# Layer-norm scale and shift as columns, scores in four quadrants, projections in the unit banks, and exponentials with their own shift and sum

## The chip, the cores and the metric

The kernel runs on the 8 cores of one Trainium2 chip. Each core does 16 of the 128 graphs with the same program and exchanges nothing with the others. The metric is the device time of the slowest core, in microseconds.

## What is computed

One transformer layer on 128 graphs of 64 nodes, hidden width 512, 8 heads of 64, feed-forward width 2048, all in fp32:

```python
nx = _layernorm(x, ln1_g, ln1_b)
q = (nx @ Wq + bq).reshape(B, S, HEADS, HEAD_DIM)      # k, v likewise
scores = jnp.einsum('bqhd,bkhd->bhqk', q, k) / np.sqrt(HEAD_DIM)
scores = jnp.where(adj_mask[:, None, :, :], scores, NEG)
attn = jax.nn.softmax(scores, axis=-1)
out = jnp.einsum('bhqk,bkhd->bqhd', attn, v).reshape(B, S, H)
x = x + out @ Wo + bo
nx = _layernorm(x, ln2_g, ln2_b)
return x + jax.nn.gelu(nx @ W1 + b1, approximate=False) @ W2 + b2
```

## The kernel before

A core has 1024 tokens: 2 tiles of 512 (TILES, TOK), each of 4 subs of 128 tokens (SL; 8 subs in all, SUBS), and a sub holds two graphs (GS). The order of each engine's work is written out by hand, and the engines meet at semaphores that count.

**Split products.** Each large operand is cut into a high part in fp32r (on ScalarE, `cut_hi`, or for h on VectorE) and the low rest (POOL's or VectorE's `cut_lo`, 'raw minus hi'). `three` (L797 to L802) then does three products of 128x512 for one of full precision. A *unit* is one 128x512 block of v, q or k in a bank of `ps_unit` and consists of 12 such products; so do a `project_out`, a `hidden` block and a `down` block (3 for each of 4 subs).

**The way of a sub.** `row_stats` and `mean_and_variance` on VectorE, rstd by a power on POOL (`norm_power`), `centre` and `normalise` on VectorE (with the layer norm's scale and shift as rows over all partitions), `turn` on PE (four transposes), `out_zT` on ScalarE (high part) and `lo_zT` on VectorE. `ln1_g` and `ln1_b` are spread over the partitions at the start by products with a row of ones (`spread_ln1`, L955), `ln2_g`, `ln2_b` and `bv` come by DMA as rows. `add_bv` on POOL adds the bias to each v.

**Attention of sub n.** `scores` (16 products of 64x64x64, L882), `apply_mask` and `shift` (maximum, subtraction) on VectorE, `exps` on ScalarE (one exponential over 128x512), `divide` on VectorE (row sum, reciprocal, product), `transpose_probs` on PE, `out_pT` on ScalarE, `attend` on PE (16 products of 64x64x64, L907), `out_o` on ScalarE and `lo_o` on VectorE (high and low part of oT, for each of two graphs), `project_out` into its own bank `ps_x1`, `residual` on VectorE. The products of `scores` go by graph, pair of heads and head:

```python
ins = pe.matmul(ps_s[part, hp, g, :], qT[i][part, hp, tokens], kT[i][part, hp, tokens],
                start=True, stop=True)
```

`part` is the half of the partitions that belongs to the head, for the operands and for the result.

**The order around the change.** Tile 0's units come first; during tile 1's units PE does the attention of subs 0 to 3 in between, and during the first eight `hidden` blocks of tile 0 that of subs 4 to 7. These eight blocks are put by without gelu (`stash`), so that ScalarE changes its function table only once, at `gelu_stashed(0)`. Then `down` and `hidden` take turns to the end. Ahead of the first v product PE runs warm-up products on the identity (WARM_UP, L965).

Of the kernel before, what the change touches and what calls it, by code (L numbers as in the profile page):

```python
# [26 lines left out]
P = 128  # L27
# [13 lines left out]
ORDER = [list(range(UNITS)), [u for u in range(UNITS) if u != SL - 1] + [SL - 1]]  # L41
# [3 lines left out]
WARM_UP = (4, 3, 2)  # L45
# [9 lines left out]
def build_program():  # L55
# [26 lines left out]
    with ctx:  # L82
# [8 lines left out]
        cols_sb = keep("cols_sb", [P, 2 * KC + FC])  # L91
        bq_col, bk_col, b1_col = cols_sb[:, 0:KC], cols_sb[:, KC:2 * KC], cols_sb[:, 2 * KC:]
# [5 lines left out]
        rowmax = keep("rowmax", [P, GS * HP])  # L98
# [24 lines left out]
        zT_lo = [at("zT0_lo", 36, [P, KC, TOK], F32R), at("zT1_lo", 28, [P, KC, TOK], F32R)]  # L123
        qT = [at("qT0", 48, [P, HP, TOK]), at("qT1", 60, [P, HP, TOK])]
# [11 lines left out]
        ln1_rows = at("ln1_rows", 92, [64, DIM])  # L136
        ones = at("ones", 93, [P, P])
# [5 lines left out]
        yT_hi, yT_lo = at("yT_hi", 32, [P, KC, TOK], F32R), at("yT_lo", 36, [P, KC, TOK], F32R)  # L143
        h = at("h", 48, [P, RING, TOK])
# [6 lines left out]
        def bank(name, shape):  # L151
# [181 lines left out]
        def _(pool):  # L333
# [53 lines left out]
            for t in range(SL):  # L387
                add_bv(t)
# [671 lines left out]
```

## Time and profile before

| | us |
|---|---|
| runs (3): median, lowest, highest | 310.45, 310.1, 311.55 |
| the profiled execution, its own time | 310.26 |
| its span on the slowest core (core 5) | 308.7 |
| spans of the eight cores | 306.7 to 308.7 |
| PE busy | 299.6 (97% of the span) |
| VectorE, POOL, ScalarE busy | 145.7, 106.6, 93.0 |
| first v product on core 5 | 10.42 |
| first scores | 51.99 |
| first down product | 149.66 |

A span runs from the first to the last instruction of a core; some 1.6 us of the execution lie around it. PE is TensorE's matmul side, DVE is VectorE, ACT is ScalarE. Engine times overlap, so the shares say who is full, and the chain that ended last says who sets the end. Matmul records overlap one another; what a product takes is the distance between two starts.

### The profile page before, as it was taken

The page shows a single profiled execution, that of the slowest core. Times are in us where ns is not written, and L with a number is a line of the kernel's source. Part 1 is how long each engine was busy: PE and PEld are TensorE (multiplying, and loading weights), DVE is VectorE, ACT ScalarE, POOL GpSimd, SP SyncE. Part 2 cuts the span into 40 slices and gives each one's busy share as a digit, 9 for nine tenths or more (in the row PEclk, how much of TensorE's full clock was granted, in tenths as well). Part 3 has the DMA queues.
Part 4 walks back from the last instruction along what each step waited for, and adds up shares of the span by engine and source line. Part 5 has one row for each costly group of instructions (what it writes and reads, how often), then busy time and mean ns, then how long its engine had stood idle before and what let it go on. Part 6 is the DMA issues. An engine that isn't in the chain of part 4 may idle for free.

```text
span 308.7 us, 5062 instructions; the slowest of 8 cores (306.7 to 308.7 us)
## 1 busy us (share of the span) xinstructions
PE 299.6 (97%) x1782; PEld 243.2 (79%) x1782; DVE 145.7 (47%) x244; ACT 93.0 (30%) x163; POOL 106.6 (35%) x94
## 2 busy tenths in 40 slices
PE   7999999999999999999999999999999999999993
PEld 4777888878886787777888888888888888888882
DVE  3867712467665646663697425453522212121123
ACT  2355254233335246555931131210010010101100
POOL 1618785961101736696399124500000000000000
PEclk9999999999999999999999999999999999999999
DMA  6999600000500590052550000000210000000003
GB/s 170 310 273 182 107 1 2 0 2 2 137 2 0 105 315 28 2 128 63 131 159 0 0 2 1 0 1 2 86 51 2 0 0 0 2 0 0 2 0 138
DMA packets 10014, 18.57 MB, mean 60 GB/s; under 512 B 1026, under 2 KB 1154, under 8 KB 9988
## 3 DMA queue, kind: packets, MB, share of 16 engines
q1 hardware_dynamic: 9984, 18.23, 22.4%
q8 instruction: 15, 0.25, 0.3%
q14 instruction: 11, 0.09, 0.1%
q10 hardware_dynamic: 4, 0.00, 0.0%
HBM read 16.14 MB, written 2.10 MB: 59 GB/s over the span
## 4 chain that ended last, share of the span: by engine, by line
PE 92%; DMA 2%; issue 2%; POOL 1%; SPq 1%; ACT 1%; DVE 0%; ACTq 0%; DVEq 0%; POOLq 0%
PE ps_unit L800 16%; PE ps_unit L802 15%; PE ps_unit L801 15%; PE ps_o L802 5%; PE ps_o L800 5%; PE ps_o L801 5%; PE ps_x L800 3%; PE ps_s L882 3%; PE ps_unit L854 3%; PE ps_x L802 2%; PE ps_x L801 2%; PE ps_s L802 2%; PE ps_s L801 2%; PE ps_s L800 2%; PE ps_pT L800 2%; PE ps_pT L802 2%
## 5 line engine op out<-in xcount | busy, mean ns | idle before, releaser
L689 DVE CAST h_hi<-h 128x512 fp32r<-128x512 f32 x32 | 16.4, 514 | 86.1 <-PE ps_o L802 86.0
L350 POOL TENSOR_TENSOR w_lo<-w_raw,w_hi 128x512 fp32r<-128x512 f32 x32 | 43.3, 1375 | 27.9 <-ACT w_hi L427 27.9
L800 PE MATMUL ps_unit<-yT_lo,w_hi 128*128 128x512 f32 x128 | 50.5, 394 | 0.1
L801 PE MATMUL ps_unit<-yT_hi,w_hi 128*128 128x512 f32 x128 | 49.9, 390 | 0.0
L802 PE MATMUL ps_unit<-yT_hi,w_lo 128*128 128x512 f32 x128 | 49.9, 390 | 0.0
L487 ACT ACTIVATE h<-ps_unit,cols_sb 128x512 f32<-128x512 f32 x24 | 16.5, 687 | 110.3 <-PE ps_unit L802 105.6
L344 POOL TENSOR_TENSOR rstd<-var_eps,neg_half 128x1 f32<-128x1 f32 x16 | 11.4, 716 | 51.1 <-DVE var_eps L602 51.0
L800 PEld LDWEIGHTS ps_unit<-yT_lo,w_hi 128*128 128x128 f32 x128 | 24.0, 188 | 5.3 <-issue 0.2
L802 PEld LDWEIGHTS ps_unit<-yT_hi,w_lo 128*128 128x128 f32 x128 | 24.0, 188 | 5.1
L801 PEld LDWEIGHTS ps_unit<-yT_hi,w_hi 128*128 128x128 f32 x128 | 24.0, 188 | 4.9
L691 DVE TENSOR_TENSOR h_lo<-h,h_hi 128x512 fp32r<-128x512 f32 x32 | 24.9, 777 | 3.3
L800 PE MATMUL ps_o<-w_lo,h_hi 128*128 128x512 f32 x64 | 24.9, 390 | 0.0
L802 PE MATMUL ps_o<-w_hi,h_lo 128*128 128x512 f32 x64 | 24.9, 389 | 0.0
L801 PE MATMUL ps_o<-w_hi,h_hi 128*128 128x512 f32 x64 | 24.9, 389 | 0.0
L427 ACT ACTIVATE w_hi<-w_raw 128x512 fp32r<-128x512 f32 x32 | 18.7, 621 | 0.0
L800 PEld LDWEIGHTS ps_o<-w_lo,h_hi 128*128 128x128 f32 x64 | 12.0, 188 | 2.5
L802 PEld LDWEIGHTS ps_o<-w_hi,h_lo 128*128 128x128 f32 x64 | 12.0, 188 | 2.5
L801 PEld LDWEIGHTS ps_o<-w_hi,h_hi 128*128 128x128 f32 x64 | 12.0, 188 | 2.5
L800 PE MATMUL ps_x<-wo_lo,oT_hi 128*128 128x512 f32 x32 | 13.0, 408 | 1.0 <-DVE oT_lo L667 0.9
L800 PE MATMUL ps_unit<-zT_lo,wk_hi 128*128 128x512 f32 x32 | 13.3, 415 | 0.0
L800 PE MATMUL ps_unit<-zT_lo,wq_hi 128*128 128x512 f32 x32 | 12.9, 403 | 0.3 <-POOL wq_lo L350 0.3
L595 DVE BATCH_NORM_STATS2 stats<-rows 128x6 f32<-128x512 f32 x16 | 11.0, 690 | 4.2 <-DMA rows<-x 3.8
(118 smaller groups left out, 573.1 us busy)
## 6 DMA issues: line engine op xcount, KB each, us to landing
w_raw<-W SPq DMA_DIRECT2D x16, 256.0 KB, 5.0
w_raw<-W SPq DMA_DIRECT2D x4, 1024.0 KB, 7.1
rows<-x SPq DMA_DIRECT2D x8, 256.0 KB, 8.3
out<-rows SPq DMA_DIRECT2D x8, 256.0 KB, 2.3
wv_raw<-Wv SPq DMA_DIRECT2D x4, 256.0 KB, 6.0
wq_raw<-Wq SPq DMA_DIRECT2D x4, 256.0 KB, 7.6
wk_raw<-Wk SPq DMA_DIRECT2D x4, 256.0 KB, 8.4
wo_raw<-Wo SPq DMA_DIRECT2D x1, 1024.0 KB, 15.3
```

The source lines that it names most:

```text
L344: pool.tensor_tensor(rstd[:, m, :], var_eps[:, m, :], neg_half[:, :], ALU.pow).then_inc(rstd_ready, 1)
L350: pool.tensor_tensor(lo, raw, hi.bitcast(FP32), ALU.subtract).then_inc(w_ready_pool, 1)
L427: act.activation(hi, raw, ACT.Copy).then_inc(w_hi_ready, 1)
L487: act.activation(h[:, q % RING, :], ps_unit[q % 2][:, :], ACT.Gelu, bias=b1_col[:, q % FC:q % FC + 1])\
L595: dve.bn_stats(stats[:, m, :], rows[:, m % SUBS, :]).then_inc(stats_ready, 1)
L689: dve.tensor_copy(h_hi[:, q % 2, :], h[:, q % RING, :]).then_inc(h_hi_ready, 1)
L691: dve.tensor_tensor(h_lo[:, q % 2, :], h[:, q % RING, :], h_hi[:, q % 2, :].bitcast(FP32), ALU.subtract)\
L800: pe.matmul(ps, lhs_hi, rhs_lo, start=start, stop=False)
L801: pe.matmul(ps, lhs_hi, rhs_hi, start=False, stop=False)
L802: return pe.matmul(ps, lhs_lo, rhs_hi, start=False, stop=stop)
L854: ins = pe.matmul(ps_unit[t % 2][:, :], (zT_hi, zT_lo)[lhs][0][:, c, own], wv[rhs][:, c, :], start=k == 0, stop=k == len(products) - 1)
L882: ins = pe.matmul(ps_s[part, hp, g, :], qT[i][part, hp, tokens], kT[i][part, hp, tokens], start=True, stop=True)
```

## The change

- The layer norm's scale and shift become columns of a table `cols` that comes with the first DMA of ScalarE's queue. `normalise` is one pass (minus mean, times rstd); the scale and shift go in behind the transposition, where they are per partition: `full_zT` (four pieces of 128x128 on ScalarE, into a full-precision tile), then `hi_zT` and `lo_zT` from that tile. `spread_ln1`, `centre` and the rows' DMAs go.
- `bv` is added to oT instead of to v (`out_o`, `lo_o`, now four pieces of 128x128 each); `add_bv` goes.
- `scores` writes to a pair of banks, and its products take the four quadrants in turn; `attend` reads the probabilities accordingly.
- The softmax's maximum is written negated, and `exps` is eight exponentials of 128x64, with the maximum as bias and the row sum as a second result. The subtraction and the row sum on VectorE go.
- `project_out` takes its bank from the two of `ps_unit`, in one stream with units and `hidden` (STREAM, BANK); `ps_x1` goes.
- The order changes: tile 1's v units of subs 1 to 3 come last, `scores` comes right behind `transpose_probs`, attention of sub 4 begins inside `hidden(1)`, and warm-up and first turns change.

```diff
-WARM_UP = (4, 3, 2)
+WARM_UP = (9, 2)
+STREAM = [("unit", n) for n in range(UNITS + SL + 1)] + [("project", 0)]
...
+BANK = {step: k % 2 for k, step in enumerate(STREAM)}
+LAST_IN_BANK = {step: STREAM[k - 2] for k, step in enumerate(STREAM) if k >= 2}
...
+        ps_pair = bank("ps_pair", [P, GS, DIM])
+        ps_s = ps_pair[:, :, 0:HP * NODES].rearrange("p g (h k) -> p g h k", k=NODES)
+        ps_o = bank("ps_o", [P, GS, DIM])
...
+            def full_zT(m):
...
+                for c in range(KC):
+                    act.activation(full[:, c, :], turned(m)[:, c, :], ACT.Identity, bias=beta_col[:, c:c + 1],
+                                   scale=g_col[:, c:c + 1]).then_inc(zT_full_ready, 1)
+
+            def hi_zT(m):
+                hi, _, full = transposed_rows(m)
+                act.wait_ge(zT_full_ready, KC * (m + 1))
+                act.activation(hi, full, ACT.Copy).then_inc(zT_hi_ready, 1)
...
             def exps(n):
-                act.wait_ge(shifted, n + 1)
-                act.activation(probs[:, :, :, :], probs[:, :, :, :], ACT.Exp).then_inc(exp_ready, 1)
+                act.wait_ge(max_ready, n + 1)
+                for hg in range(HP * GS):
+                    ins = act.activation(p3[:, hg, :], p3[:, hg, :], ACT.Exp, bias=minus_max[:, hg:hg + 1],
+                                         accum_out=rowsum[:, hg:hg + 1])
+                ins.then_inc(exp_ready, 1)
...
+                for hp in range(HP):
+                    act.activation(by_graph(oT_hi, hp), ps_o[:, :, hp * NODES:(hp + 1) * NODES], ACT.Identity,
+                                   bias=bv_col[:, hp:hp + 1]).then_inc(oT_hi_ready, 1)
...
+                dve.tensor_scalar(normed(m), rows[:, m % SUBS, :], moments[:, m, 0:1], rstd[:, m, 0:1], ALU.subtract,
+                                  ALU.mult).then_inc(z_ready, 1)
...
+                dve.wait_ge(oT_hi_ready, HP * (n + 1))
+                for hp in range(HP):
+                    ins = dve.scalar_tensor_tensor(out=by_graph(oT_lo, hp),
...
+                for hp in range(HP):
+                    for g in range(GS):
+                        tokens = slice((GS * t + g) * NODES, (GS * t + g + 1) * NODES)
                         for e in range(2):
                             part = slice(e * DH, (e + 1) * DH)
-                            ins = pe.matmul(ps_s[part, hp, g, :], qT[i][part, hp, tokens], kT[i][part, hp, tokens],
-                                            start=True, stop=True)
+                            out_part = slice((e ^ g) * NODES, ((e ^ g) + 1) * NODES)
+                            ins = pe.matmul(ps_s[out_part, g, hp, :], qT[i][part, hp, tokens],
+                                            kT[i][part, hp, tokens], start=True, stop=True)
...
-            for t, turn_next_at in enumerate((6, 6, 6, None)):
+            turn(0)
             warm_up(WARM_UP[1])
-            turn(0)
-            warm_up(WARM_UP[2])
+            turn(1)
+            for t, turn_next_at in enumerate((None, 4, 4, None)):
```

How the order of instructions moves, at three places. First VectorE, tile 1, from residual(0) on to `lo_o(1)`. Before:

```order
L676 TENSOR_TENSOR rows<-ps_x,rows 128x512
L595 BN_STATS stats<-rows 128x6
L600 BN_AGGR moments<-stats 128x2
L602 TENSOR_SCALAR var_eps<-moments 128x1
L614 SCALAR_TENSOR_TENSOR z<-rows,moments,g_row 128x512
L624 SCALAR_TENSOR_TENSOR z<-z,rstd,b_row 128x512
L647 TENSOR_TENSOR probs<-ps_s,mask 128x512
L651 TENSOR_REDUCE rowmax<-probs 128x8
L653 TENSOR_TENSOR probs<-probs,rowmax 128x512
L667 TENSOR_TENSOR oT_lo<-ps_o,oT_hi 128x4x64 x2
```

Now:

```order
L687 TENSOR_TENSOR rows<-ps_unit,rows 128x512
L620 BN_STATS stats<-rows 128x6
L625 BN_AGGR moments<-stats 128x2
L627 TENSOR_SCALAR var_eps<-moments 128x1
L660 TENSOR_TENSOR probs<-ps_pair,mask 128x2x4x64
L665 TENSOR_REDUCE minus_max<-probs 128x8
L634 TENSOR_SCALAR z<-rows,moments,rstd 128x512
L676 SCALAR_TENSOR_TENSOR oT_lo<-ps_o,cols_sb,oT_hi 128x128 x4
```

The mask of sub 2 moves ahead of the normalisation but stays behind residual and statistics.

Second ScalarE, the last attention step (sub 7), from the last cut ahead of it. Before:

```order
L427 ACTIVATE w_1_hi<-w_1_raw 128x512
L461 ACTIVATE probsT<-ps_pT 128x512
L481 ACTIVATE h<-h 128x512 x2
L467 ACTIVATE oT_hi<-ps_o 128x4x64 x2
L476 ACTIVATE h<-ps_unit,cols_sb 128x512 x2
L427 ACTIVATE w_2_hi<-w_2_raw 128x512
```

Now:

```order
L427 ACTIVATE w_3_hi<-w_3_raw 128x512 x4
L488 ACTIVATE h<-ps_unit,cols_sb 128x512
L474 ACTIVATE probsT<-ps_pT 128x512
L488 ACTIVATE h<-ps_unit,cols_sb 128x512
L493 ACTIVATE h<-h 128x512 x2
L480 ACTIVATE oT_hi<-ps_o,cols_sb 128x128 x4
L427 ACTIVATE w_0_hi<-w_0_raw 128x512
```

A stash (L488) now stands between out_pT(7) and the two gelus (L493), and `out_o(7)` (L480) behind them.

Third PE, tile 1, the end of a projection and the start of the next step. Before:

```order
L802 MATMUL ps_x<-wo_hi,oT_lo 128x512
L868 MATMUL ps_zT<-ident,z 128x128 x4
L891 MATMUL ps_pT<-ident,probs 128x128 x4
L800 MATMUL ps_unit<-zT_lo,wk_hi 128x512
L801 MATMUL ps_unit<-zT_hi,wk_hi 128x512
```

Now:

```order
L818 MATMUL ps_unit<-wo_hi,oT_lo 128x512
L886 MATMUL ps_zT<-ident,z 128x128 x4
L910 MATMUL ps_pT<-ident,probs 128x128 x4
L901 MATMUL ps_pair<-kT_63,qT_61 64x64 x16
L816 MATMUL ps_unit<-zT_lo,wk_hi 128x512
```

The scores of the next sub move ahead of the unit that stood between.

## Rows read from the trace of the kernel before

**Rows 1.** The page: busy time of PE, and the shares of the chain by engine
```profile
PE 299.6 (97%) x1782; PEld 243.2 (79%) x1782; DVE 145.7 (47%) x244; ACT 93.0 (30%) x163; POOL 106.6 (35%) x94
...
PE 92%; DMA 2%; issue 2%; POOL 1%; SPq 1%; ACT 1%; DVE 0%; ACTq 0%; DVEq 0%; POOLq 0%
```

**Rows 2.** The chain in order of time: start us, us on the chain, what
```profile
51.99 1.08 PE ps_s L882 x32
53.07 0.43 PE ps_unit L800
...
62.98 0.60 PE ps_o L907 x32
...
93.60 0.67 PE ps_o L907 x32
...
94.35 0.67 ACT oT_hi L467 x2
...
95.51 0.76 DVE oT_lo L667 x2
...
96.52 0.47 PE ps_x L800
...
149.66 0.23 PE ps_s L800
```

**Rows 3.** Windows: length, busy us of each engine, PEclk, DMA share, GB/s
```profile
10.40:14.20 3.80, 3.78 (x11) 3.11 (x12) 3.57 (x6) 0.29 (x1) 1.95 (x3) 1.00 0.95 320
...
147.00:304.00 157.00, 156.96 (x700) 129.57 (x698) 59.72 (x93) 29.76 (x49) 28.26 (x22) 1.00 0.08 23
```

**Rows 4.** Spans and granted clock of the cores
```profile
core 5: 308.7 us, clock 0.998
...
core 7: 306.7 us, clock 1.000
```

**Rows 5.** Timeline of core 5, PE and POOL at the start: start us, us, instruction
```profile
8.89 0.55 POOL L344 TENSOR_TENSOR rstd<-var_eps,neg_half 128x1 f32<-128x1 f32 x1
...
10.42 2.04 PE L854 MATMUL ps_unit<-wv_hi,zT_hi 128*128 128x512 f32 x4 [0.41 <-ACT zT_hi L437]
```

**Rows 6.** Timeline of core 7, PE, the same products
```profile
10.34 1.16 PE L854 MATMUL ps_unit<-wv_hi,zT_hi 128*128 128x512 f32 x4
```

**Rows 7.** Groups of VectorE by shape: busy us, mean ns of one, idle before
```profile
L653 DVE TENSOR_TENSOR probs<-probs,rowmax 128x512 f32<-128x512 f32 x8 | 8.0, 1001 | 0.8
...
L667 DVE TENSOR_TENSOR oT_lo<-ps_o,oT_hi 128x256 fp32r<-128x256 f32 x16 | 6.0, 414 | 3.6 <-ACT oT_hi L467 3.6
...
L657 DVE TENSOR_REDUCE rowsum<-probs 128x8 f32<-128x512 f32 x8 | 5.5, 686 | 2.9 <-ACT probs L457 2.9
...
L614 DVE SCALAR_TENSOR_TENSOR z_next<-rows,moments,ps_o 128x512 f32<-128x512 f32 x4 | 3.0, 748 | 0.0
```

**Rows 8.** Groups of ScalarE by shape
```profile
L487 ACT ACTIVATE h<-ps_unit,cols_sb 128x512 f32<-128x512 f32 x24 | 16.5, 687 | 110.3 <-PE ps_unit L802 105.6 <-DVE h_lo L691 4.7
...
L467 ACT ACTIVATE oT_hi<-ps_o 128x256 fp32r<-128x256 f32 x16 | 5.3, 383 | 6.7 <-PE ps_o L907 6.7
L457 ACT ACTIVATE probs<-probs 128x512 f32<-128x512 f32 x8 | 5.0, 631 | 11.4 <-DVE probs L653 11.4
...
L445 ACT ACTIVATE v<-ps_unit 128x512 f32<-128x512 f32 x8 | 4.8, 597 | 9.2 <-PE ps_unit L802 6.5 <-PE ps_unit L854 2.6
...
L494 ACT ACTIVATE table_probe<-neg_half 128x1 f32<-128x1 f32 x1 | 0.2, 203 | 0.0
```

**Rows 9.** Timeline of VectorE behind project_out(0), which ends at 69.79
```profile
69.97 0.69 DVE L676 TENSOR_TENSOR rows<-ps_x,rows 128x512 f32<-128x512 f32 x1 [1.47 <-PE ps_x L802]
...
71.85 0.15 DVE L602 TENSOR_SCALAR var_eps<-moments 128x1 f32<-128x1 f32 x1
```

**Rows 10.** Timeline of ScalarE behind out_pT(7)
```profile
141.31 1.28 ACT L481 ACT_TABLE_LOAD   x1
142.60 1.15 ACT L481 ACTIVATE h<-h 128x512 f32<-128x512 f32 x2
```

More of the change, by code:

```diff
@@ L385, in _ @@
             norm_power(7)
-            pool.wait_ge(bv_loaded, 16)
-            for t in range(SL):
-                add_bv(t)
             for c in range(KC):
@@ L393, in _ @@
                 add_bo(n)
-            for t in range(SL - 1):
-                add_bv(SL + t)
             norm_power(SUBS)
@@ L518, in _ @@
                 out_unit(0, K0 + c)
-                out_zT(SL + c)
+                full_zT(SL + c)
+                hi_zT(SL + c)
                 cut_hi(O_CHUNK + c)
@@ L738, in _ @@
             apply_mask(0)
-            shift(0)
+            find_max(0)
             divide(0)
-            for n in range(SL):
-                if n < SL - 1:
-                    apply_mask(n + 1)
-                    shift(n + 1)
-                lo_o(n)
-                if n < SL - 1:
-                    divide(n + 1)
+            apply_mask(1)
+            find_max(1)
+            lo_o(0)
+            divide(1)
+            for n in range(SL - 1):
                 residual(n)
@@ L750, in _ @@
                 mean_and_variance(SUBS + n)
-                centre(SUBS + n)
+                if n < SL - 2:
+                    apply_mask(n + 2)
+                    find_max(n + 2)
+                normalise(SUBS + n)
                 if n:
                     lo_zT(SUBS + n - 1)
-                normalise(SUBS + n)
+                lo_o(n + 1)
+                if n < SL - 2:
+                    divide(n + 2)
+            residual(SL - 1)
+            row_stats(SUBS + SL - 1)
+            mean_and_variance(SUBS + SL - 1)
+            apply_mask(SL)
+            normalise(SUBS + SL - 1)
+            find_max(SL)
+            lo_zT(SUBS + SL - 2)
             lo_zT(SUBS + SL - 1)
-            apply_mask(SL)
-            shift(SL)
             divide(SL)
@@ L762, in _ @@
                     apply_mask(n + 1)
-                    shift(n + 1)
+                    find_max(n + 1)
                 lo_o(n)
@@ L955, in down @@
                     ins.then_inc(mlp_done, 1)
-            def spread_ln1():
-                for r, ps in ((0, ps_g), (1, ps_b)):
-                    pe.wait_ge(ln1_loaded[r], 16)
-                    at_row = slice(32 * r, 32 * r + 1)
-                    ins = pe.matmul(ps[:, :], ones[at_row, :], ln1_rows[at_row, :], start=True, stop=True)
-                ins.then_inc(ln1_spread, 1)
             def warm_up(products):
@@ L986, in _ @@
             scores(0)
-            for u in range(1, SL):
-                unit(1, u)
-            transpose_probs(0)
-            scores(1)
+            for j in range(1, SL):
+                unit(1, j, between=(lambda: (transpose_probs(0), scores(1))) if j == SL - 1 else None)
             attend(0)
-            unit(1, Q0)
+            unit(1, SL)
             project_out(0)
@@ L1005, in _ @@
             turn(SUBS + SL - 2)
+            scores(SL)
             unit(1, UNITS - 2)
-            unit(1, UNITS - 1, between=lambda: turn(SUBS + SL - 1), before_chunk=KC - 1)
-            scores(SL)
+            unit(1, UNITS - 1, between=lambda: turn(SUBS + SL - 1), before_chunk=1)
             hidden(0)
-            hidden(1)
-            hidden(2)
-            for t in range(SL):
+            transpose_probs(SL)
+            scores(SL + 1)
+            hidden(1, between=lambda: attend(SL))
+            project_out(SL)
+            for t in range(1, SL):
                 n = SL + t
```

359 lines of the change are left out of this document (175 added, 184 removed).

## The prediction

> **What bounds the kernel now.** I read the page first: PE is busy 97% of the span and carries 92% of the chain that ended last [rows 1], so the span is PE's program plus the places where PE stands still. Then the chain in order of time, which gives the true cost of a step, from its start to the next one's: 0.23 us for a 128x512 product [rows 2]. A unit or a projection is 12 such products, 2.75 us; behind a 64x64 group its first takes 0.43, so 2.95. The chain also shows what the attention steps cost in `scores`, 1.08 us, and in `attend`, 0.60 to 0.67 us, for the same 32 records [rows 2]. PE's idle places in the attention part are few. The largest is at project_out(3): the way attend -> two `oT_hi` -> two `oT_lo` -> product takes 2.25 us, of which half a unit, 1.6, covers all but 0.7 [rows 2]. With 0.2 us each at project_out(0) and at the last `turn` of tile 0 I count 1.2 us. The rest of the program after down(0) has no gap to win: PE stands 0.04 us in 157 us [rows 3]. So what counts is the head, the scores, and how long ScalarE and VectorE take between two PE steps.
>
> **Scores (gain 3.8 us).** Each `scores` has the same 16 products of 64x64x64 as `attend`, and now they go round four quadrants and two banks as `attend`'s do. I take `attend`'s 0.60: 8 x (1.08 - 0.60) = 3.8. The bounds are 0 (the quadrants don't matter) and 3.8 (no row does 32 such records in less than 0.60 [rows 2]). In the old order successive score products already alternate between the two row halves of the array, and so do `attend`'s; only the column half differs, and `attend` is 0.48 us shorter. The Trainium skill ("TensorE: Matmul & The Clock Gate", Part 3, The mechanism) says that a weight load overlaps a running matmul only where the row group differs: by that alone nothing would be gained here, and the sum would be 3.8 us higher; the row of `attend` speaks for the quadrants.
>
> **Changed neighbours (cost 1.3 us).** `attend` stood behind `scores` in seven steps and now stands behind a unit (0.67, not 0.60 [rows 2]); `scores` now stands before a unit in several, whose first product then takes 0.43 for 0.23. Seven times 0.07 and four times 0.2 is 1.3. Bounds 0 and 2.
>
> **Head (gain 1.3 us).** Cores differ by up to 2.0 us in span [rows 4], and they differ at the start: the first four v products take 2.04 us on core 5 and 1.16 on core 7 [rows 5, 6]. These are a distance of 0.46 and of 0.23 us, TensorE's lower and upper level (1.2 and 2.4 GHz), though the granted clock of that stretch reads 1.00 [rows 3]. Ahead of them lie the 1-row products of `spread_ln1` and small gaps. The change puts nine dense warm-up products ahead of turn(0) and drops `spread_ln1`; I take it that all cores then start fast. But turn(1) comes ahead of the first v product and still waits for the rstd of sub 1, which POOL computes behind the first wv_lo, to 9.44 us [rows 5]; with a normalisation (0.5) and the turn (0.7) behind it PE is at first_v(0) at about 10.7, not 10.4. ScalarE now cuts four 128x128 pieces and one copy for each turn (about 2.0 us where one copy took 0.60), so first_v(2) and first_v(3) each wait some 0.4 us. Core 5 gains 1.3 us of its 2.0, core 7 next to nothing; the slowest core counts. Bounds: 0 (the clock comes no earlier) and 2.0.
>
> **What is taken off POOL and VectorE**, add_bv on POOL, the shift (8.0 us on VectorE), the row sums (5.5 [rows 7]) and one of two normalise passes, is worth nothing by itself: the two engines carry 1% and 0% of the chain [rows 1], and the largest wait is a latency, not a load. The DMAs that go (two ln1 rows on ScalarE's queue, bv, two ln2 rows and later b2 on SP's) and `cols`, now first on ScalarE's queue, lie beside POOL's and PE's wait for x; w1's first two loads are released two units sooner, which nobody waits for. In the stage of the k units ScalarE now has per unit 0.6 + 1.3 + 0.1 + 0.6 + 0.5 = 3.1 us (kT, four pieces, sync, hi, cut of wo) against PE's 2.75 + 0.44 = 3.2: covered, by little; if a piece costs 0.1 more, it isn't, and unit(1, 1), which needs the last zT_lo, waits up to 1 us. I take 0.
>
> **The lengths on ScalarE and VectorE.** 512 columns from PSUM take 0.597 us, 256 take 0.383; a bias column adds 0.09 (0.687) [rows 8]. So 128 columns with bias are 0.37, and as two back-to-back pieces start 0.29 apart at 0.38 long (0.67 for two) [rows 2, 8], successive ones start 0.27 apart. Four (`out_o`) end 1.17 us after their start; before, two took 0.67. An exponential of 64 columns is 0.25 (between 0.203 for one column and 0.631 for 512 [rows 8]) plus 0.09, distance 0.245: eight take 2.06, before 0.63. VectorE's oT_lo of 256 columns is 0.414, of 512 with a scalar 0.748 [rows 7]: four of 128 take 1.14, before 0.76. The softmax way itself is nearly unchanged, as a shift of 1.00 and a row sum of 0.69 go [rows 7] and 1.43 come. But the way attend -> project_out grows from 2.25 to 0.08 + 1.17 + 0.05 + 1.14 + 0.25 = 2.7 us, and `out_o` and `lo_o` no longer overlap, since `lo_o` waits for all four pieces.
> A second pointer (`full_zT`'s scale column) has no row; it costs 0 or, as the bias, 0.09 a piece, and I take 0.05. The Trainium skill ("ScalarE: Activation LUTs", What ACT_TABLE_LOAD costs) says about 93 ns for each pointer operand, which the bias row agrees with; by it the sum would be some 0.3 us higher.
>
> **New stalls of PE, step by step**, with T at transpose_probs(n), and PE's way to project_out(n) of 0.44 + 0.60 + 2.95 + 0.65 + 2.95 = 7.6 us in the steps n = 1, 2, 5, 6:
> - n = 1: residual and statistics now stand ahead of apply_mask(2) on VectorE, and take 2.03 us from T + 0.18 [rows 9]. Mask and maximum end at 3.75, exponentials at 5.85, `out_o` queued behind them at 7.0, `lo_o` at 8.2, PE 8.45: 0.9 us.
> - n = 2: the same, 0.44 earlier: 0.4.
> - n = 3: out_pT(3) stands behind full_zT(9) on ScalarE, attend(3) waits 0.35; then one half of a unit (1.6) covers a way of 2.7 plus a cut of w1: 1.2.
> - hidden(0) behind turn(11) 0.2; transpose_probs(4) behind exps(4), which starts after hi_zT(11), 0.3; project_out(4), covered by half of hidden(1), 1.1.
> - n = 5 and 6: `out_o` queues behind exps and the stash, 0.35 each.
> - n = 7: stash(6) now precedes the two gelus, and so waits for hidden(6). From its end: 0.26 to the stash, 0.6, a table load of 1.28, two gelus 1.15, `out_o` 1.17, `lo_o` 1.2, 0.25: 5.9 us [rows 10]. PE has attend and hidden(7), 3.6 us: 2.3. Before, load and gelus ran beside hidden(6), from 141.31 to 143.75 [rows 10].
> Together 7.45 us, in place of the 1.2. The hidden waits lie behind one another, so nothing later hides them: down(0) moves by their sum.
>
> **The sum** against the profiled execution, 310.26 us (span 308.7; the median of the runs is 0.19 above it): - 3.8 + 1.3 - 1.3 + 7.45 - 1.2 = +2.45, 312.7 us. Half a per cent, 1.55 us, is about what a measurement here can tell from no change.
>
> **Rivals.**
> - *The short pieces cost only their columns* (faster). If a 64-column exponential starts 0.1 us after the last and a 128-column piece 0.15 to 0.18, exps take 0.9 and each attend -> project_out way 1.9. The stalls of n = 1, 2, 5, 6 go, n = 3 and 4 keep 0.9 together and n = 7 some 1.2; with the rest about 2.3: 310.26 - 3.8 - 1.2 + 2.3 = 307.6. It decides from a distance of about 0.15 per exponential. For it: the matmul engine's neighbours overlap their instructions already, by 0.1 us. Against it: the 0.29 of 256 columns and the 0.203 of one column [rows 2, 8].
> - *The row sums cost extra on ScalarE.* No row shows an exponential with a sum. A result of one column costs 0.203 by itself, 0.11 beyond the overlap; eight of them lengthen exps by up to 0.9, and this reaches PE in five steps (n = 1, 2, 4, 5, 6): up to +4, 316.5 us.
> - *The quadrants don't overlap*: scores stay at 1.08, +3.8, 316.5 us. Against it the rows of `attend`.
> - *The warm-up doesn't bring the upper level earlier*: the gain of 1.3 goes, 314 us. Nine products in a row stand nowhere in the old program, so no row excludes it.
>
> **The chances.** Forecast 0.43 (310.7 to 314.7), short pieces 0.32, sums 0.17, quadrants 0.04, warm-up 0.04. Of the forecast's 0.43 I put 0.15 within half a per cent of no change; of the first rival's 0.32, 0.27 below. That gives 0.27 faster, 0.20 the same, 0.53 slower. The range runs from 307.5 to 316.5: it cuts the deep half of the first rival and the sums at their bound with other costs added. The forecast's own range is 310.7 to 314.7.
>
> **What would show it.** In the profile after: `scores` in 32 records over 0.6 us; first v products 1.1 us on every core; eight exponentials over 2.0 to 2.2 us; waits of PE for `oT_lo` of 6 to 7 us in total, the longest, over 2 us, ahead of project_out(7) behind a table load; and from the first scores to down(0) 97.7 - 3.8 + 1.3 + 6.25 = 101.4 us, where it was 97.7 [rows 2]. The prediction is wrong if these waits sum to under 3 us, or if exps take under 1.3 us or over 2.7.

## The result, and the profile after

The changed kernel takes 321.4 to 326.1 us (median 322.8), ratio 1.041 to the kernel before (95% interval 1.031 to 1.051): slower. The profiled execution, 321.41 us, is 11.15 above that of before; its spans are 318.6 to 320.1. Runs in which one die was disturbed are left out, here and in the medians below.

From the page of the kernel after (slowest core: 7), busy times and the chain that ended last:

```profile
PE 297.5 (93%) x1782; PEld 239.1 (75%) x1782; DVE 124.4 (39%) x229; ACT 135.0 (42%) x362; POOL 93.9 (29%) x85
...
PE 71%; ACT 14%; DVE 6%; issue 5%; DMA 2%; POOL 1%; SPq 0%; DVEq 0%; ACTq 0%; POOLq 0%
```

PE had 92% of the chain and has 71; ScalarE had 1% and has 14 [rows 1]. ScalarE is far from full (42% busy). It counts because it is late where PE waits. PE's waits (engine, tile, line, releaser: us in total, times, longest):

```profile
PE ps_unit L816 <- DVE oT_lo L676: 7.9, 6, 2.2
PE ps_pT L886 <- DVE z L634: 2.0, 1, 2.0
...
PE ps_zT L886 <- DVE z L634: 1.8, 1, 1.8
PE ps_pT L910 <- DVE probs L671: 1.5, 2, 0.8
PE ps_unit L875 <- ACT zT_hi L447: 1.3, 2, 0.6
PE ps_unit L816 <- ACT kT L462: 1.0, 1, 1.0
PE ps_o L926 <- ACT probsT L474: 0.6, 1, 0.6
PE ps_unit L957 <- ACT yT_hi L447: 0.5, 1, 0.5
```

The waits for `oT_lo` are at project_out 1 and 3 to 7; the one at project_out(2), 0.98, is put down to the bank (kT), which ScalarE empties behind `out_o`. Groups of ScalarE by shape; [rows 8] has one exponential of 631 ns a sub:

```profile
L468 ACT ACTIVATE probs<-probs,minus_max 128x64 f32<-128x64 f32 x64 | 21.3, 339 | 6.4 <-DVE minus_max L665 6.4
L468 ACT ACTIVATION_READ_ACCUMULATOR probs<-probs,minus_max 128x1 f32 x64 | 12.3, 192 | 0.0
L441 ACT ACTIVATE yT_full<-ps_zT,cols_sb 128x128 f32<-128x128 f32 x24 | 9.0, 457 | 16.0 <-PE ps_zT L886 16.0
L480 ACT ACTIVATE oT_hi<-ps_o,cols_sb 128x128 fp32r<-128x128 f32 x32 | 9.0, 361 | 2.4 <-PE ps_o L926 2.3
```

Each row sum is an instruction of its own. In the timeline (ScalarE at sub 6, then ScalarE, VectorE and PE at sub 7) it stands between two exponentials, which start 0.33 us apart:

```profile
128.58 0.33 ACT L468 ACTIVATE probs<-probs,minus_max 128x64 f32<-128x64 f32 x1
128.82 0.19 ACT L468 ACTIVATION_READ_ACCUMULATOR probs<-probs,minus_max 128x1 f32 x1
128.91 0.33 ACT L468 ACTIVATE probs<-probs,minus_max 128x64 f32<-128x64 f32 x1
...
152.00 0.69 ACT L488 ACTIVATE h<-ps_unit,cols_sb 128x512 f32<-128x512 f32 x1 [2.17 <-PE ps_unit L818]
152.71 1.28 ACT L493 ACT_TABLE_LOAD   x1
154.01 1.15 ACT L493 ACTIVATE h<-h 128x512 f32<-128x512 f32 x2
155.06 1.12 ACT L480 ACTIVATE oT_hi<-ps_o,cols_sb 128x128 fp32r<-128x128 f32 x4
...
156.29 1.13 DVE L676 SCALAR_TENSOR_TENSOR oT_lo<-ps_o,cols_sb,oT_hi 128x128 fp32r<-128x128 f32 x4 [6.72 <-ACT oT_hi L480]
...
157.67 0.47 PE L816 MATMUL ps_unit<-wo_lo,oT_hi 128*128 128x512 f32 x1 [2.19 <-DVE oT_lo L676]
...
159.51 0.63 PE L816 MATMUL ps_unit<-wo_lo,oT_hi 128*128 128x512 f32 x1
159.94 0.63 PE L817 MATMUL ps_unit<-wo_hi,oT_hi 128*128 128x512 f32 x1
```

The eight exponentials of a sub take 2.67 us, and 2.76 with the last row sum. The last rows show what the prediction has nowhere: inside project_out(7) the products come 0.43 apart, which is TensorE's lower level (1.2 GHz). The windows of core 7 show it there and at the start (length, busy us of each engine, then granted clock, DMA share, GB/s), where [rows 3] reads 1.00:

```profile
11.00:15.00 4.00, 3.70 (x12) 2.62 (x11) 3.28 (x6) 2.44 (x6) 3.52 (x3) 0.62 0.99 311
157.60:162.10 4.50, 4.43 (x13) 3.51 (x14) 3.43 (x4) 4.50 (x10) 1.96 (x2) 0.62 0.00 0
162.10:316.00 153.90, 153.90 (x688) 127.38 (x687) 53.88 (x88) 31.03 (x56) 27.42 (x22) 1.00 0.07 22
```

At the start the granted clock alone misleads: on cores 1, 4, 5 and 6 it reads 1.00 between 11 and 15 us, while the first four v products take 2.04 to 2.06 us, the lower level. There the distance of the products decides, as in [rows 5, 6].

The chain has the scores at 0.62 for 1.08 [rows 2]:

```profile
62.53 0.62 PE ps_pair L901 x32
```

**Where 11.4 us of span went.** The first scores start at 53.2 for 52.0 (+1.2). From there to down(0) it is 108.8 for 97.7 (+11.1). The rest takes 158.0 for 159.0 (cores of one run differ by as much). The middle piece, *the stretch* below, is the best measure of an experiment: whatever the head does to a core, it is the same within 0.4 us on all cores that stay at the upper level in it (only in a_two_quads do two such cores differ by more). Before it is 97.7. After it is 107.2 on core 0, which stays high, and 108.5 to 108.9 on the seven that fall in project_out(7).

### The profile page after: what moved, and what is told of

The parts are those of the page before. It is cut to its first block, busy times and chain, and to the rows that moved or that the text cites. A ratio compares the mean times of both kernels' runs of the same rounds, so it can differ in the third digit from the quotient of the medians.

```text
span 320.1 us, 5178 instructions; the slowest of 8 cores (318.6 to 320.1 us)
## 1 busy us (share of the span) xinstructions
PE 297.5 (93%) x1782; PEld 239.1 (75%) x1782; DVE 124.4 (39%) x229; ACT 135.0 (42%) x362; POOL 93.9 (29%) x85
## 4 chain that ended last, share of the span: by engine, by line
PE 71%; ACT 14%; DVE 6%; issue 5%; DMA 2%; POOL 1%; SPq 0%; DVEq 0%; ACTq 0%; POOLq 0%
PE ps_unit L816 13%; PE ps_unit L818 12%; PE ps_unit L817 12%; ACT probs L468 5%; PE ps_o L816 5%; PE ps_o L817 5%; PE ps_o L818 5%; ACT zT_full L441 3%; PE ps_unit L875 3%; PE ps_pT L816 2%; PE ps_pair L817 2%; PE ps_pair L816 2%; PE ps_pair L818 2%; PE ps_pT L818 2%; PE ps_pT L817 2%
## 5 line engine op out<-in xcount | busy, mean ns | idle before, releaser
L816 PE MATMUL ps_unit<-yT_lo,w_hi 128*128 128x512 f32 x120 | 47.6, 397 | 0.0
L818 PE MATMUL ps_unit<-yT_hi,w_lo 128*128 128x512 f32 x120 | 46.8, 390 | 0.0
L817 PE MATMUL ps_unit<-yT_hi,w_hi 128*128 128x512 f32 x120 | 46.7, 390 | 0.0
L816 PEld LDWEIGHTS ps_unit<-yT_lo,w_hi 128*128 128x128 f32 x120 | 22.5, 188 | 4.9
L356 POOL TENSOR_TENSOR rstd<-var_eps,neg_half 128x1 f32<-128x1 f32 x16 | 9.8, 617 | 53.7 <-DVE var_eps L627 51.1
L468 ACT ACTIVATE probs<-probs,minus_max 128x64 f32<-128x64 f32 x64 | 21.3, 339 | 6.4 <-DVE minus_max L665 6.4
L816 PE MATMUL ps_unit<-wo_lo,oT_hi 128*128 128x512 f32 x32 | 13.6, 425 | 8.9 <-DVE oT_lo L676 7.9
L676 DVE SCALAR_TENSOR_TENSOR oT_lo<-ps_o,cols_sb,oT_hi 128x128 fp32r<-128x128 f32 x32 | 9.0, 343 | 27.0 <-ACT oT_hi L480 27.0
L816 PEld LDWEIGHTS ps_unit<-wo_lo,oT_hi 128*128 128x128 f32 x32 | 6.3, 196 | 13.1 <-issue 12.0
L441 ACT ACTIVATE yT_full<-ps_zT,cols_sb 128x128 f32<-128x128 f32 x24 | 9.0, 457 | 16.0 <-PE ps_zT L886 16.0
```

Source lines behind the costliest of these rows:

```text
L356: pool.tensor_tensor(rstd[:, m, :], var_eps[:, m, :], neg_half[:, :], ALU.pow).then_inc(rstd_ready, 1)
L441: act.activation(full[:, c, :], turned(m)[:, c, :], ACT.Identity, bias=beta_col[:, c:c + 1], scale=g_col[:, c:c + 1]).then_inc(zT_full_rea ...
L468: ins = act.activation(p3[:, hg, :], p3[:, hg, :], ACT.Exp, bias=minus_max[:, hg:hg + 1], accum_out=rowsum[:, hg:hg + 1])
L816: pe.matmul(ps, lhs_hi, rhs_lo, start=start, stop=False)
L817: pe.matmul(ps, lhs_hi, rhs_hi, start=False, stop=False)
L818: return pe.matmul(ps, lhs_lo, rhs_hi, start=False, stop=stop)
```

## The experiments

Kernels a_... start from the changed kernel, b_... from the one before. Ratios are to the kernel before on the same chip, whose median was 310.5 to 311.8. The stretch decides on what an edit does behind the first scores; a median also holds the head, where single cores are late.

| run | stretch at the upper level | median us | ratio, 95% interval |
|---|---|---|---|
| before | 97.7 | 310.5 | |
| changed | 107.2 | 322.8 | 1.041 (1.031 to 1.051) |
| a_sum_dve | 104.6 to 105.0 | 322.0 | 1.035 (1.030 to 1.040) |
| a_one_exp | 101.4 | 320.8 | 1.031 (1.024 to 1.037) |
| a_n7 | 104.9 | 320.6 | 1.030 (1.027 to 1.033) |
| a_bv_rows | 100.4 | 316.1 | 1.015 (1.010 to 1.021) |
| a_bv_n7 | 99.1 | 313.7 | 1.009 (1.006 to 1.013) |
| a_two_quads (one execution) | 109.4 and 110.4 | 327.7 | |
| a_fixed | 96.2 | 308.5 | 0.993 (0.990 to 0.995) |
| a_best | 96.3 | 308.8 | 0.993 (0.991 to 0.995) |
| a_norm1_first | 107.2 | 322.0 | 1.034 (1.030 to 1.038) |
| a_warm11 | 107.2 to 107.4 | 326.1 | 1.047 (1.042 to 1.052) |
| a_warm5 | 107.1 | 323.2 | 1.039 (1.035 to 1.043) |
| b_quad | 96.8 | 310.4 | 0.997 (0.994 to 0.999) |
| b_quad2 | 95.1 | 308.3 | 0.992 (0.988 to 0.995) |
| b_cols_first | 97.6 | 310.9 | 1.001 (0.999 to 1.004) |

### The exponentials: a_sum_dve, a_one_exp

```diff
# a_sum_dve
-                    ins = act.activation(p3[:, hg, :], p3[:, hg, :], ACT.Exp, bias=minus_max[:, hg:hg + 1],
-                                         accum_out=rowsum[:, hg:hg + 1])
+                    ins = act.activation(p3[:, hg, :], p3[:, hg, :], ACT.Exp, bias=minus_max[:, hg:hg + 1])
...
+                dve.tensor_reduce(rowsum[:, :], p3, AX.X, ALU.add).then_inc(rowsum_ready, 1)
```

> The changed kernel, but its eight exponentials give no row sums; VectorE sums the rows in divide as the old kernel did. Theory A (the reading of the accumulator, 0.09 us per exponential, stands in ScalarE's queue ahead of out_o): the pitch of an exponential falls from 0.33 to 0.24, eight take 2.0 us for 2.7, the waits for oT_lo at project_out 1, 2, 5 and 6 shrink by about 0.6 each, and the time falls by 2.4 us to about 319. The waits at transpose_probs(0) and (4) stay, since a row sum of 0.69 comes back on VectorE. Theory B (the order of PE and VectorE sets the waits, the mask behind residual and statistics): waits and time stay within 0.5 us of the changed kernel. Theory C (the reads cost nothing beside the exponentials): the pitch stays 0.33.

Timeline of ScalarE in a_sum_dve (core 6), the exponentials of one sub:

```profile
119.34 2.02 ACT L469 ACTIVATE probs<-probs,minus_max 128x64 f32<-128x64 f32 x8
```

2.02 us, where the prediction had 2.06 and the changed kernel takes 2.67. The waits at project_out 1, 2, 5 and 6 fall from 1.40, 0.99, 1.01 and 1.01 to 0.66, 0.41, 0.25 and 0.30, and the stretch by 2.2 to 2.6 us. Theory A holds for the mechanism; B and C fall. Its 319 us missed: the median falls by 0.8 only. In the profiled execution cores 1, 2, 4 and 7 start the first v product at 12.6 to 15.8 us (10.6 to 11.5 in the changed kernel), and half of the cores still fall in project_out(7).

```diff
# a_one_exp
+                dve.tensor_tensor(p3, p3, spread(minus_max), ALU.add).then_inc(shifted, 1)
...
+                act.activation(probs[:, :, :, :], probs[:, :, :, :], ACT.Exp).then_inc(exp_ready, 1)
```

> The changed kernel with the exponentials undone: VectorE adds the negated maximum (1.00 us) and sums the rows (0.69), ScalarE does one exponential of 0.63. Theory A (ScalarE's length ahead of out_o): ScalarE's queue is 2.0 us shorter per step, the waits at project_out 1, 2, 5 and 6 (4.4 us together) fall under 1.0 us together; those at transpose_probs(0) and (4) stay about 0.7 each, project_out 3, 4 and 7 are untouched: the time falls by 3.5 to 4 us, to about 317.5. Theory B (order): the mask still stands behind residual and statistics, waits stay within 1 us, time over 320.5.

The stretch falls by 5.8, more than expected: theory A. The four waits are gone, and so is the one of 0.8 at transpose_probs(0); that at transpose_probs(4) falls to 0.55. Those at attend(3) and project_out 3, 4 and 7 stay. The mask stands behind residual and statistics here as in the changed kernel, so the order alone makes none of the four. The median, 320.8, would by itself fit theory B; it shows less than the stretch because a core was late at the head (core 7 of the profiled execution starts the first v product at 18.05 us, below).

### The table load at sub 7: a_n7

```diff
-                stash(2 * t)
                 if t == SL - 1:
                     gelu_stashed(0)
                     gelu_stashed(1)
+                stash(2 * t)
```

> The changed kernel with one move on ScalarE: at sub 7 the table load and the two gelus stand ahead of stash(6), not behind it. The wait of 2.19 us at project_out(7) falls under 0.5 us. Theory A (TensorE's fall to the lower level in project_out(7) follows from that wait): the granted clock stays 1.00 there and the 8 products at 0.43 us go back to 0.23: 1.9 + 1.6 = 3.5 us less, 318. Theory B (the lower level comes whatever stands there): only 1.9 us, 319.5, and a stretch at the lower level is still seen between 150 and 165 us. Below the size of theory B (0 to 1 us) the wait moves to another place.

PE at the start of project_out(7) in a_n7 (core 7), with no wait ahead and products 0.23 us apart behind the first:

```profile
155.08 0.47 PE L816 MATMUL ps_unit<-wo_lo,oT_hi 128*128 128x512 f32 x1
155.38 0.39 PE L817 MATMUL ps_unit<-wo_hi,oT_hi 128*128 128x512 f32 x1
155.61 0.40 PE L818 MATMUL ps_unit<-wo_hi,oT_lo 128*128 128x512 f32 x1
```

The wait is gone, and the fall behind it on all eight cores: the stretch is 3.9 us less than on the changed kernel's low cores, 2.3 less than on its high one. The table load in the wrong place costs 2.2 and the fall another 1.6. The median falls by 2.2 only, not to 318, since cores are late at the head (in the profiled execution cores 1, 2 and 4 start the first v product at 13.7 to 15.8 us). Of one thing theory A has too much: core 0 of the changed kernel stands the same 2.19 us without falling. Over all profiles, 40 of the 56 cores that stand 2.19 us there fall (the changed kernel, a_sum_dve, a_one_exp, a_two_quads, a_norm1_first, a_warm11, a_warm5), and none of the 40 that stand 1.06 us or less (a_n7, a_bv_rows, a_bv_n7, a_fixed, a_best). So the stand makes the fall possible, not certain.

### The four pieces of out_o and lo_o: a_bv_rows, a_bv_n7

`add_bv` on POOL comes back, and

```diff
-                for hp in range(HP):
-                    act.activation(by_graph(oT_hi, hp), ps_o[:, :, hp * NODES:(hp + 1) * NODES], ACT.Identity,
-                                   bias=bv_col[:, hp:hp + 1]).then_inc(oT_hi_ready, 1)
+                for g in range(GS):
+                    act.activation(oT_hi[:, :, g * NODES:(g + 1) * NODES],
+                                   ps_o[:, g, 0:HP * NODES].rearrange("p (h q) -> p h q", q=NODES), ACT.Copy)\
+                       .then_inc(oT_hi_ready, 1)
```

`lo_o` likewise, each piece waiting for its own half.

> The changed kernel with the bias of v back as a row added to v on POOL, so that out_o and lo_o are two pieces without bias each, which overlap. Theory A (the four pieces lengthen the way attend to project_out by 0.45, six times on PE's path): the waits for oT_lo fall from 7.9 to 5 to 5.5 us and the time by 2 to 2.7. Theory B (exponentials and stash queued ahead of out_o set the way, not its own length): the waits fall by under 1 us. The risk is a new wait of attend(5) for POOL's addition, which stands behind four cuts of w1.

The stretch falls by 6.8, some three times what theory A has; this is the largest single part. Parts do not add up: a_one_exp alone gave 5.8, and much of both is the same waits. Timeline of a_bv_rows (core 0) at sub 7, ScalarE, VectorE and PE:

```profile
148.86 0.64 ACT L496 ACTIVATE oT_hi<-ps_o 128x256 fp32r<-128x256 f32 x2
...
149.32 0.76 DVE L694 TENSOR_TENSOR oT_lo<-ps_o,oT_hi 128x256 fp32r<-128x256 f32 x2 [5.96 <-ACT oT_hi L496]
...
150.34 0.47 PE L832 MATMUL ps_unit<-wo_lo,oT_hi 128*128 128x512 f32 x1 [1.06 <-DVE oT_lo L694]
```

From the start of `out_o` to the first product it is 1.48 us; in the changed kernel 2.61 (155.06 to 157.67 above). The second piece of oT_hi runs beside the first of oT_lo, while in the changed kernel all four pieces of oT_hi (155.06 to 156.18) precede those of oT_lo (156.29 to 157.42). So the difference is 1.13, not 0.45 (the edit changes the number of pieces, the bias column and the common wait together; no run separates them): the 2.25 of the kernel before [rows 2] hold a queue. There `lo_o(3)` starts at 95.51 and not at 94.8, since VectorE has a centring, a low part and a normalisation ahead of it. The waits of 8.9 at project_out 1 to 7 are 1.7 now, and transpose_probs(4) waits 0.6 more. At the four steps behind the exponentials 0.3 or less is left, although the eight exponentials with row sums are still there.

> The changed kernel with the bias of v back in v (out_o and lo_o in two overlapping pieces) and the table load with its gelus ahead of stash(6); the eight exponentials with row sums stay. From the first scores to down(0): a_bv_rows took 100.4 and still waited 1.06 at project_out(7). Theory A (what is left are waits for probabilities at transpose_probs(0) and (4), 0.8 and 1.4, and for probsT at attend(3), 0.5): 99.3 us in that stretch, and a median near 314.5. Theory B (the exponentials' accumulator reads still reach PE elsewhere once these waits are gone): no gain, 100.4.

99.1: theory A. Left are 1.3 us at transpose_probs(4), 0.8 at transpose_probs(0), 0.5 and 0.6 at attend(3) and hidden(0), and 0.6 for oT_lo.

### The quadrants: a_two_quads, b_quad, b_quad2

```diff
# a_two_quads
-                            out_part = slice((e ^ g) * NODES, ((e ^ g) + 1) * NODES)
+                            out_part = part
```

> The changed kernel, but in scores the column half of a product is again that of its row half, as in the kernel before; bank, loop order and everything else stay as changed (graph 0 in one bank, graph 1 in the other). Theory A (it is the four quadrants that let the products overlap): scores go back to 1.08 us for the 32 records. Theory B (two banks are what was missing): they stay at 0.62.

The chain of a_two_quads (core 0):

```profile
56.04 1.08 PE ps_pair L901 x32
```

Theory A: two banks without the other column halves bring nothing: the 32 records take 1.08 us again, where the four quadrants take 0.62. The stretch is 109.4 and 110.4 on the two high cores and 111.6 to 112.1 on low ones, about 3 us above the changed kernel. The Trainium skill ("TensorE: Matmul & The Clock Gate", Part 3, The mechanism) lets a weight load overlap a running product only where the row group differs. The row half changes from product to product in both kernels, so by this alone both would take the same time; 1.08 against 0.62 shows that the column half matters as well.

b_quad takes the change of `scores` (L901) and of `x` in `attend` into the kernel before, with the bank of ps_zT as second of the pair.

> The kernel before with the scores alone changed: products take the four quadrants and a pair of banks (its second bank is that of ps_zT; the turn of sub 11 goes to the other bank). Theory A (the scores' gain is real and nothing hides it): each scores takes 0.62 for 1.08, eight save 3.7 us, attend and first products behind them cost at most 0.5: 307.0 us. Theory B (the gain turns into waits of transpose_probs or project_out, whose cover is 0.46 shorter): 309 to 310.5, with PE's waits over 3 us in total where they are 1.8 beyond the warm-up.

PE's waits in b_quad (core 0):

```profile
PE ps_o L912 <- ACT probsT L462: 1.5, 4, 0.5
...
PE ps_x L802 <- DVE oT_lo L669: 0.7, 1, 0.7
...
PE ps_pair L887 <- DVE yT_lo L631: 0.6, 1, 0.6
```

The scores take 0.62, yet only 0.9 of 3.7 us arrive in the stretch: 1.5 go because scores(n+1) was the cover of out_pT(n) ahead of attend(n), 1.1 because the shared bank and hidden(0) now wait for low parts of yT. Theory B, for most of it. b_quad2 gives the cover back. Besides the moves of attend shown here, two low parts go earlier on VectorE (`lo_zT(8)`, `lo_o(3)`), and hidden(0) begins with its high products:

```diff
-            attend(0)
-            unit(1, Q0)
+            unit(1, Q0, between=lambda: attend(0), before_chunk=1)
...
+                    hidden(t + 3, between=lambda: attend(n))
```

> The kernel before with quadrant scores (as b_quad), and the cover that shorter scores took away given back: attend(0) and attend(4) to (6) behind the first of four chunks of the unit or hidden block that follows, lo_zT(8) ahead of centre(9) and lo_o(3) ahead of lo_zT(9) on VectorE, hidden(0) with its high products first. Theory A (b_quad's gain went into four waits for probsT, 1.5, and two for yT_lo, 1.1, and project_out(3) waits 0.7 for lo_o behind VectorE's queue, not for its way): the stretch from the first scores to down(0) falls from 96.8 to 93.3 to 94, the median to 307 or 307.5, faster than both kernels. Theory B (the waits only move to project_out): 96 or more, 310.

95.1 us, 2.6 under before, and 308.3 us in all, 0.8% faster than before. Which of the moves brought how much was not run. It is 1.1 over the upper end of theory A's stretch: project_out(4) to (6) wait 0.4, 0.2 and 0.2 now, and that part is theory B's.

### The head: a_norm1_first, a_warm11, a_warm5, b_cols_first

```diff
# a_norm1_first, on POOL
             norm_power(0)
+            norm_power(1)
             cut_lo(V_CHUNK)
-            norm_power(1)
# a_warm11, a_warm5
-WARM_UP = (9, 2)
+WARM_UP = (9, 11)
+WARM_UP = (9, 5)
```

The chain that they are about, in the latest core seen (core 7 of a_one_exp; ScalarE, POOL, VectorE, PE). Wv's first chunk landed at 12.1:

```profile
12.15 0.63 ACT L429 ACTIVATE wv_hi<-wv_raw 128x512 fp32r<-128x512 f32 x1 [9.10 <-DMA wv_raw<-Wv]
...
12.93 1.26 POOL L364 TENSOR_TENSOR wv_lo<-wv_raw,wv_hi 128x512 fp32r<-128x512 f32 x1 [6.36 <-ACT wv_hi L429]
14.14 0.55 POOL L358 TENSOR_TENSOR rstd<-var_eps,neg_half 128x1 f32<-128x1 f32 x1
...
14.80 1.59 DVE L633 TENSOR_SCALAR z<-rows,moments,rstd 128x512 f32<-128x512 f32 x1 [7.11 <-POOL rstd L358]
...
16.53 1.09 PE L889 MATMUL ps_pT<-ident,z 128*128 128x128 f32 x4 [8.10 <-DVE z L633]
```

Since turn(1) precedes the first v product, PE depends on the weight's landing through five steps.

PE at the head of the changed kernel, core 7 and then core 4, shows the level by the four transpositions of a turn:

```profile
7.47 0.63 PE L886 MATMUL ps_zT<-ident,z 128*128 128x128 f32 x4 [1.78 <-DVE z L634]
...
10.58 0.63 PE L886 MATMUL ps_pT<-ident,z 128*128 128x128 f32 x4 [2.03 <-DVE z L634]
11.03 1.28 PE L875 MATMUL ps_unit<-wv_hi,zT_hi 128*128 128x512 f32 x4
12.61 2.04 PE L875 MATMUL ps_unit<-wv_hi,zT_lo 128*128 128x512 f32 x4 [0.30 <-DVE zT_lo L645]
...
7.46 1.08 PE L886 MATMUL ps_zT<-ident,z 128*128 128x128 f32 x4 [1.34 <-DVE z L634]
...
10.99 2.05 PE L875 MATMUL ps_unit<-wv_hi,zT_hi 128*128 128x512 f32 x4
```

At turn(0) cores 0, 2, 3 and 7 are at the upper level (0.62 to 0.63 us for the four), the others at the lower (1.08 to 1.09). Cores 0 and 2 have lost it by turn(1), cores 3 and 7 lose it within the first v products.

> The changed kernel with one move on POOL: the power for sub 1 (norm_power(1)) stands ahead of cut_lo(V_CHUNK), not behind it. Theory A (the head: turn(1), now ahead of the first v product, waits through rstd(1) for the first wv chunk, its cut on ScalarE and its low part on POOL): z(1) is ready by 8.6 us, the wait of 2.0 us (5 and 8 on late cores) at turn(1) goes, the first v product follows the first wv_hi by 1.5 to 3 us where it was 4.1 to 5.9, and the stretches at the lower level between 11 and 20 us get fewer: 2 to 3 us less than the changed kernel, and less scatter. Theory B (the head is bound by the landing of Wv and by the four pieces of full_zT all the same): first v within 0.5 us of before, time unchanged.

Mostly theory B. The wait at turn(1) falls to 0.6 on core 4, but the first v products start at 10.4 to 11.5 (10.6 to 11.5 in the changed kernel), seven cores of eight start them low, and the median is 0.8 lower, within the scatter. z(1) then runs beside POOL's wv_lo and takes 1.41 us for 0.55, and four pieces of `full_zT(0)` and the copy behind them end at 10.5 anyway.

> The changed kernel with 11 warm-up products for 2 between turn(0) and turn(1), so that PE does not stand for the 2.0 us ahead of turn(1). Theory A (TensorE falls to its lower level because it has stood): on most cores the first v products take 1.17 us for 2.04 and there is no stretch at the lower level before 30 us; 1 to 2 us less in the slowest core. Theory B (the level falls for another reason): the fall at the start comes as before, time unchanged within 1 us. The wait for z(1) itself is not touched, so the start of the first v product stays at wv_hi + 4.1.

Six cores of eight do the first four v products in 1.16 to 1.19 us, the upper level [rows 6], where two did in the changed kernel (1.21 and 1.28 us). Four of the six are still low at turn(0) and rise during the eleven products, so the level follows from filling the stand. But the eleven take 3.8 to 4.2 us on these four (2.6 where the core is high already) and end after z(1) is ready, and first v comes at 11.0 to 12.7 on the six. Four cores still fall in project_out(7). A late Wv (11.1 on core 7) adds to the profiled time. Theory A for the level, and a miss for the time, which is 3.3 us longer.

> The changed kernel with 5 warm-up products for 2 between turn(0) and turn(1), nothing else. Theory A (the warm-ups cure the level): the first v products take 1.2 to 1.4 us on most cores for 2.05, no later stretch at the lower level before 30 us on these cores, the first v product itself starts as in the changed kernel (wv_hi + 4.1), and first scores come 1 to 1.5 us sooner than with the same wv_hi before; the fall in project_out(7) stays: median 320 to 321. Theory B (it takes POOL's move too, since PE still stands 1 us for z(1) behind the warm-ups): most cores start low, 322.

Six cores start at 1.16 to 1.45, one at 1.58, one at 1.99, with turn(1) at 10.2 to 11.6. So theory A holds for the start. The median is not lower: cores 3, 4 and 6 start the first v product at 12.5 to 13.1, cores 1, 4 and 6 are at the lower level for a while before 30 us, and seven cores fall in project_out(7).

> The kernel before with one DMA moved: cols goes first on ScalarE's queue, as in the changed kernel, not behind wk on SP's. In the changed kernel's runs the first cut of Wv starts at 7.0 to 12.2 us, with one late core in half of the runs; in the kernel before at 5.6 to 7.0. Theory A (128 short rows of cols on a second queue ahead of Wv delay its landing): the first wv_hi starts at 6.5 to 8 us and late cores (9 us or more) appear; 0.5 to 3 us more in the slowest core. Theory B (late landings are chance or come from elsewhere): as before, 5.6 to 7.5, time unchanged.

The first cuts start at 6.3 to 8.3 us in its profile, no core is late there, and the time is the same: theory B (b_quad, without the move, has them at 7.0 to 7.7). It is weak evidence, since late first cuts are not in every profile: they come at 9.0 to 12.2 us on one or two cores in seven of the eleven a_ profiles, and on none in the changed kernel's own. They stay without a cause.

### Together: a_fixed, a_best

> As a_bv_n7, and besides one exponential with VectorE's addition and row sum, the power for sub 1 ahead of cut_lo(V_CHUNK) on POOL, and 5 warm-up products for 2 between the turns. What stays of the change: columns for the layer norm, quadrants, projections in the unit banks, the order. Theory A (row sums, four pieces and stash(6) were the whole of the loss behind the first scores): 97.5 to 98 us from the first scores to down(0), the same as the kernel before, since the scores' gain of 3.7 is given back by the waits at attend(3), turn(11) and hidden(0) and by products that start behind 64x64 groups. Theory B (the order itself costs more): over 99. At the head the warm-ups end before z(1) is ready, so the first v products take 1.2 us on most cores, and the median is 311 to 312.5.

The first v products take 1.32 to 1.39 on all eight cores, and no core falls anywhere in this profile. The stretch is 96.2, better than theory A, and the kernel is 0.7% faster than before; it beats the changed one by 14 us with the same quadrants, layer-norm columns, banks and, but for three warm-up products, order of PE.

> As a_fixed, with three moves of order: out_pT(n) ahead of full_zT on ScalarE, lo_o(n+1) ahead of lo_zT on VectorE, and turn(2) and turn(3) two products sooner inside first_v. Theory A (the waits that a_fixed keeps are places in a queue): attend(3) 0.5, project_out(3) 0.4 and the two waits for zT_hi of 0.6 each go or halve: 1.2 to 1.9 us less than a_fixed's 308.5, 306.6 to 307.3, the fastest of all. Theory B (each turns into another wait: hidden(0) for yT_hi, turn(3) for z(3)): 308 or more.

Theory B: the stretch is 96.3. Timeline of PE in a_best (core 0), project_out(3):

```profile
95.18 0.47 PE L835 MATMUL ps_unit<-wo_lo,oT_hi 128*128 128x512 f32 x1 [1.12 <-DVE oT_lo L697]
```

attend(3) no longer waits, but out_o(3) now stands behind full_zT, hi_zT and a cut, and 0.4 has become 1.1. The head gained nothing: on the six cores without a late Wv the first scores start at 51.4 to 52.9 us, on a_fixed's eight at 51.2 to 52.7.

## Why the prediction missed

The sign was right, the size was not: 11.15 us where the sum had 2.45, and over the range's upper end. From the first scores to down(0) it had 101.4 us; 107.2 came on the one core that stays at the upper level, 108.8 on most others. The steps that failed are the length of the eight exponentials, which left out the row sums, and the head; the fall in project_out(7) was missing. By its own steps:

- **Scores (-3.8):** right; 0.62 for 1.08, and a_two_quads shows the reason.
- **Eight exponentials in 2.06 us:** the step that failed in the middle. The price of a row sum was taken as nothing in the sum. Without row sums they take 2.02; with them 2.7. The rival "the row sums cost extra on ScalarE" had the mechanism (0.11 each; measured 0.09). a_sum_dve gives back 2.2 to 2.6 of its "up to +4".
- **New stalls (7.45):** measured 11.6. The four behind the exponentials are 4.4 for 2.0; without the reads they would be 1.6. project_out(4) (1.17 for 1.1), project_out(3) with attend(3) (1.8 for 1.55) and project_out(7) (2.19 for 2.3) are right. transpose_probs(0), 0.8, was missed; transpose_probs(4), 0.8 for 0.3, and hidden(0), 0.5 for 0.2, were short. The waits put down to oT_lo are 7.9 for the 6 to 7 it expected, with the longest ahead of project_out(7) as it said.
- **Way attend to project_out, 2.7:** right (2.6). But it was set against a 2.25 that holds 0.7 of VectorE's queue; against the true 1.48 the four pieces are the dearest part of the change, which a_bv_rows shows.
- **Changed neighbours (+1.3):** about 2.8: 11.1 less the waits' growth (10.4), less the fall (1.6), plus 3.7. Behind each stand the first product takes 0.30 for 0.23 and a transposition 0.63 for 0.44. This one is worked out, not measured alone.
- **The lower level in project_out(7) (1.6):** nowhere in the text. a_n7 shows that it goes with the wait.
- **Head (-1.3):** +1.2, a miss of 2.5. The first v product came as predicted (10.6 to 11.5 for 10.7). But nine warm-ups ahead of turn(0) brought the upper level to four cores only, and two of these lost it in the stand of 1.6 to 2.0 us ahead of turn(1): six of eight started the first v product low. Cores 3 and 7 started high and fell behind it. So the 1.3 us gained by the level did not come. The rival on the warm-up allowed for a gain of 0, not a loss. The two waits for zT_hi are 0.6 each for 0.4.
- **full_zT's second pointer, 0.05 taken:** 0.10 (457 ns against 361 with one). The Trainium skill ("ScalarE: Activation LUTs", What ACT_TABLE_LOAD costs) has about 93 ns for each pointer operand; the row agrees.

Together 2.45 + 4.1 (stalls) + 1.5 (neighbours) + 1.6 (fall) + 2.5 (head) - 1.0 (rest) = 11.15.

Left open: what makes Wv land late on some cores, and what decides whether a core falls behind the same wait. The four quadrants within a single bank were not tried.

## What to carry to other kernels

Where PE is the bound, count what stands on the way between two PE steps, not how busy the helpers are: two halves that overlap (1.48 us) beat four pieces with a bias and one common wait (2.6), even if the pieces save POOL eight additions. When a covered step gets shorter, look at what it covered: of the scores' 3.7 us 0.9 came through at first, and 2.6 after attend and its neighbours had been moved. Behind a wait of some 2 us look for a second bill at TensorE's lower level; here it was 1.6 us.

## What the runs showed of the hardware

- An exponential with a row sum issues a second instruction (192 ns, 0.09 us of pitch) on ScalarE.
- VectorE is slower beside POOL: the normalisation of 128x512 takes 0.55 us alone and 1.41 beside POOL's wv_lo in a_norm1_first (core 4), 1.59 in a_one_exp (core 7). The Trainium skill ("SBUF — State Buffer", Who interferes with whom) names one pair of ports that these two share; the rows fit.
- 32 score records take 1.08 us in two quadrants and 0.62 in four, with the same two banks (a_two_quads and the changed kernel).
- TensorE fell to 1.2 GHz inside project_out(7) on 40 of 56 cores behind a wait of 2.19 us in an otherwise dense program, and on none of 40 where that wait was 1.06 us or less.
